# Moving the wait for the second table behind the first scatter of a pair

## The chip, the cores and the metric

The kernel runs on one core of a Trainium2 chip. The metric is the device time of one execution in microseconds (us). The kernel before takes 2610.91 us, the median of three runs (2610.54 to 2617.3).

## The reference

The program computes two layers of a graph network on 3125 nodes with 160 features each and 100,000 edges, with a residual and a layer norm after each. The second layer is the one that matters here:

```python
w = relu(edge_feature @ W_fc1) @ W_fc2              # 224 weights an edge
xs, xv = s[dst], v[dst]                             # gather by dst
tp = concatenate([w0 * xs, w3 * dot(xv, sh1), (w1 * xs) * sh1, w2 * xv, w4 * cross(xv, sh1)])
agg = segment_sum(tp, src, num_segments=N) / 32     # scatter-add by src
out = agg @ W_out + skip                            # then gates, residual, layer norm
```

Here `src` of the edge index is where an edge's message is added to. Several edges of one tile of 128 can have the same target node. The kernel multiplies by `W_out` ahead of the sum, so that a message has 192 numbers (`OW`).

## The kernel before

Edges are cut into 784 tiles of 128 (`TILES`), four tiles a group (196 groups, `NGRP`) and two tiles a pair (392 pairs, `NPAIR`). The first layer takes the first 1060 us or so. Then comes the second layer's loop over the pairs, on five engines at once, coupled by semaphores:

- SP loads the edges' data and windows of node features (`load4`, `load_window`).
- PE gathers node features by a one-hot product (L1118), makes the edge weights (`ps_w`, L1084), multiplies the products by the output weights (`ps_o`, L1094 and L1096) and, two pairs later, adds up those edges of a tile that have one target (`ps_d`, L1105).
- DVE forms the products (`prod`, L1565), finishes the messages (L1572, L1576) and computes the target rows of the scatter (`moved`, L1583, and `sidx`, L1586, which adds to the semaphore `sidx_done`).
- ACT copies `ps_d` into `summed` (L839), a ring of four pairs. Before it writes a slot it waits until both scatters of the pair four back have landed.
- POOL adds each tile of `summed` to a table in HBM by an indirect DMA with addition (L644), two a pair. It issues nothing else in this loop.

There are four tables (`NTAB`). Even pairs use tables 0 and 1, odd pairs tables 2 and 3; so a pair's first scatter goes to table 0 or 2 and its second to table 1 or 3. An adding scatter reads a row and writes it later, so two scatters to one table may not be in flight together: each must wait until the last one into its table, two pairs back, has landed. Its landing adds 16 to the table's semaphore `tab_in[k]`.

In the loop the order on POOL is written out in `scatter`. For one pair the old order is: the wait for the first table, the wait for the second table, the wait for `sidx_done`, an increment of the semaphore `passed`, the first scatter, the second scatter. `since` is a wait that is left out where its count is 0. `settled` is `since` followed, in the loop, by `sem_inc(passed, 1)`; nobody waits for `passed`. In the profile `since` is line L78, the increment L86, the loop's own instructions L97. `steps(pool, NPAIR, scatter, 4, 4)` writes the first four pairs out and runs the others in a loop of four pairs a turn.

When the last scatters have landed, SP loads the four tables in five parts (`load_table`, L568), DVE adds them, PE adds the skip term, and gates, residual and layer norm follow.

Of the kernel before, what the change touches and what calls it, by code (L numbers as in the profile page):

```python
# [74 lines left out]
def since(eng, sem, count):  # L75

    if not isinstance(count, int) or count > 0:
        eng.wait_ge(sem, count)  # L78


def settled(eng, sem, count, passed):


    since(eng, sem, count)
    if not isinstance(count, int):
        eng.sem_inc(passed, 1)  # L86
# [54 lines left out]
def gnn_kernel(nc, t, out):  # L141
    top = ExitStack()
    with top:
# [6 lines left out]
        def sem(ctx, name):  # L150
            return ctx.enter_context(nc.semaphore(name))
# [33 lines left out]
        passed = sem(top, "passed")  # L185
# [16 lines left out]
        with ExitStack() as cs:  # L202
# [133 lines left out]
            tab_in = [sem(cs, f"tab_in{i}") for i in range(NTAB)]  # L336
# [3 lines left out]
            moved_done, sidx_done, rank_set = (sem(cs, n) for n in ("moved_done", "sidx_done", "rank_set"))  # L340
# [243 lines left out]
            def _(pool):  # L584
# [52 lines left out]

                def scatter(u, j, r):
                    into = [(r * 2 + k) % NTAB for k in range(2)]
                    for k in range(2):  # L640
                        since(pool, tab_in[into[k]], 16 * (j * 2 + r // 2))
                    settled(pool, sidx_done, u + 1, passed)
                    for k in range(2):
                        pool.indirect_dma_start(  # L644
                            out=t["tabs"][into[k]],
                            out_offset=bass.IndirectOffsetOnAxis(ap=sidx[:, r, k:k + 1], axis=0),
                            in_=summed[:, r, k, 0:OW], in_offset=None, compute_op=ALU.add,
                        ).then_inc(tab_in[into[k]], 16)
                steps(pool, NPAIR, scatter, 4, 4)

                chained = [0]
# [1139 lines left out]
```

## Time and profile before

| | us |
|---|---|
| median of the runs | 2610.91 |
| profiled execution | 2622.61 |
| its span, first to last instruction | 2620.7 |
| PE busy | 2431.0 (93%) |
| POOL busy | 2006.8 (77%) |
| DVE busy | 1637.9 (62%) |
| ACT busy | 1001.4 (38%) |
| scatters, L644, 784 of them | 1226.6 busy, 280.3 idle before them |

The busy time of POOL for an indirect DMA is the time it works on issuing it; the data moves afterwards. A DMA piece in the chain of waits reaches from the start of the issue to the landing. "Idle before" is the time in which the engine did nothing ahead of an instruction, with the name of what came last before it by the profile. Where several waits stand in a row, that name can be wrong. Register, branch and semaphore instructions (POOLq in the chain) are not counted as busy.

### The profile page before, as it was taken

How to read it: one execution, taken by the hardware profiler on the slowest of the kernel's cores; microseconds unless marked ns; L12 is line 12 of the kernel's file. 1: busy time of each engine (PE TensorE's matmuls, PEld its weight loads, DVE VectorE, ACT ScalarE, POOL GpSimd, SP SyncE). 2: the span in 40 equal slices, each digit the busy share in tenths (PEclk: the TensorE clock that was granted, in tenths of full speed). 3: DMA queues.
4: the chain of work that ended last, by engine and by line, in shares of the span. 5: the costliest groups of instructions: out<-in, count | busy, mean ns of one | idle time of the engine just before them, and what ended most of it. 6: DMA issues, size and time to landing. Idle time of an engine off the chain costs nothing.

```text
span 2620.7 us, 79078 instructions
## 1 busy us (share of the span) xinstructions
PE 2431.0 (93%) x24656; PEld 1890.5 (72%) x24656; DVE 1637.9 (62%) x4537; ACT 1001.4 (38%) x2591; POOL 2006.8 (77%) x1630
## 2 busy tenths in 40 slices
PE   8789898888889898899999999999999999999996
PEld 5445555555455554799999999999888888888882
DVE  4768556565565565466666666666666666666654
ACT  2232333323233322344444444444444444444432
POOL 4767777777777776388888888888888888888884
PEclk6778778878788878799999999999999999999998
DMA  7344444444444444488888888888888888888877
GB/s 225 96 134 129 131 116 133 131 117 131 125 121 128 129 118 121 102 144 143 142 144 139 144 144 142 143 142 144 140 138 143 139 139 143 139 140 140 139 108 197
DMA packets 396790, 357.86 MB, mean 137 GB/s; under 512 B 60784, under 2 KB 347472, under 8 KB 396400
## 3 DMA queue, kind: packets, MB, share of 16 engines
q0 software_dynamic: 150528, 141.40, 37.8%
q1 hardware_dynamic: 241584, 209.82, 28.9%
q10 hardware_dynamic: 4544, 4.93, 0.6%
q8 instruction: 75, 1.23, 0.2%
q14 instruction: 59, 0.48, 0.1%
HBM read 248.16 MB, written 133.44 MB: 146 GB/s over the span
## 4 chain that ended last, share of the span: by engine, by line
POOL 28%; issue 24%; PE 23%; DMA 17%; DVE 5%; SPq 1%; ACT 1%; POOLq 1%; DVEq 0%; ACTq 0%
POOL tab L644 15%; DMA tab<-summed,sidx 12%; POOL gat L626 12%; PE ps_o L1096 3%; DMA gat<-f,gidx 3%; PE ps_w L1084 3%; PE ps_d L1105 2%; PE ps_o L1094 2%; PE ps_w L931 2%; PE ps_x L1118 2%; DVE feats L1409 2%; PE ps_hy L865 1%; PE ps_h L924 1%; PE ps_h L918 1%; PE ps_x L1058 1%
## 5 line engine op out<-in xcount | busy, mean ns | idle before, releaser
L644 POOL DMA_INDIRECT tab<-summed,sidx x784 | 1226.6, 1565 | 280.3 <-issue 210.6
L626 POOL DMA_INDIRECT gat<-f,gidx x784 | 751.2, 958 | 272.6 <-issue 224.6
L1565 DVE TENSOR_TENSOR prod<-ps_w,xg 128x768 f32<-128x768 f32 x392 | 375.5, 958 | 168.2 <-PE ps_w L1084 145.4
L1096 PE MATMUL ps_o<-ro_v,prod 128*128 128x96 f32 x3136 | 479.1, 275 | 0.0
L1096 PEld LDWEIGHTS ps_o<-ro_v,prod 128*128 128x128 f32 x3136 | 414.1, 192 | 0.0
L1084 PE MATMUL ps_w<-hid,wf 64*128 64x128 f32 x4704 | 368.9, 289 | 2.3 <-ACT hid L821 2.0
L1084 PEld LDWEIGHTS ps_w<-hid,wf 64*128 64x128 f32 x4704 | 293.7, 187 | 70.9 <-issue 42.2
L1094 PE MATMUL ps_o<-ro_s,prod 96*128 96x96 f32 x1568 | 330.2, 292 | 13.0 <-DVE msg L1576 12.0
L839 ACT ACTIVATE summed<-ps_d 128x386 f32<-128x386 f32 x392 | 193.0, 492 | 384.5 <-DMA tab<-summed,sidx 311.3
L820 ACT ACTIVATE xg<-ps_x 128x768 f32<-128x768 f32 x392 | 296.3, 808 | 111.4 <-PE ps_x L1118 102.7
L1105 PE MATMUL ps_d<-msg,same 128*128 128x193 f32 x1568 | 333.0, 334 | 3.7 <-ACT summed L839 3.5
L1404 DVE TENSOR_TENSOR feats<-ps_w,gat 128x512 f32<-128x512 f32 x196 | 135.2, 690 | 260.2 <-DMA gat<-f,gidx 131.3
L1094 PEld LDWEIGHTS ps_o<-ro_s,prod 96*128 96x128 f32 x1568 | 235.9, 190 | 62.5 <-issue 19.3
L833 ACT ACTIVATE msg<-ps_o 128x192 f32<-128x192 f32 x392 | 130.3, 332 | 332.3 <-PE ps_o L1096 325.2
L1105 PEld LDWEIGHTS ps_d<-msg,same 128*128 128x128 f32 x1568 | 247.7, 191 | 4.9 <-issue 4.3
L865 PE MATMUL ps_hy<-feats,sel 128*32 128x320 f32 x1568 | 182.8, 545 | 54.8 <-DVE feats L1409 47.6
L1583 DVE SCALAR_TENSOR_TENSOR moved<-summed,rank_i,rel_f 128x2 f32<-128x2 f32 x392 | 86.8, 221 | 216.8 <-ACT summed L839 199.2
L931 PE MATMUL ps_w<-w,h 64*128 64x192 f32 x1568 | 219.6, 405 | 0.0
L759 ACT ACTIVATE parts<-ps_hy 128x320 f32<-128x320 f32 x196 | 85.7, 437 | 337.0 <-PE ps_hy L865 327.6
L1409 DVE TENSOR_TENSOR feats<-ps_w,gat 128x384 f32<-128x384 f32 x392 | 198.4, 548 | 0.0
L1118 PE MATMUL ps_x<-hot,xt 32*128 32x128 f32 x4704 | 187.8, 289 | 3.3 <-DMA xt<-feat 3.3
L1572 DVE TENSOR_TENSOR ash<-ps_o,sh 128x192 f32<-128x192 f32 x392 | 139.1, 355 | 73.7 <-ACT msg L833 67.0
(271 smaller groups left out, 3106.3 us busy)
## 6 DMA issues: line engine op xcount, KB each, us to landing
xt<-in_src_rows SPq DMA_DIRECT2D x196, 256.0 KB
xt<-feat SPq DMA_DIRECT2D x784, 36.0 KB
xt<-in_ea SPq DMA_DIRECT2D x196, 128.0 KB
feat<-xt SPq DMA_DIRECT2D x25, 576.0 KB
hot_dst<-in_dst_rows SPq DMA_DIRECT2D x98, 128.0 KB
gat<-f,gidx POOLq DMA_INDIRECT x784
hot_dir<-sh_rows SPq DMA_DIRECT2D x98, 128.0 KB
xt<-hot_dst SPq DMA_DIRECT2D x196, 64.0 KB
```

The costliest lines, as they stand in the source:

```text
L626: pool.indirect_dma_start(out=gat[:, r % 4, k, :], out_offset=None, in_=t["f0"], in_offset=bass.IndirectOffsetOnAxis(ap=gidx[:, r // 4, at ...
L644: pool.indirect_dma_start(out=t["tabs"][into[k]], out_offset=bass.IndirectOffsetOnAxis(ap=sidx[:, r, k:k + 1], axis=0), in_=summed[:, r, k ...
L820: act.activation(xg[:, r, 2 * i:2 * i + 2, :], ps_x4[:, 2 * i:2 * i + 2, 0:3 * P], ACT.Copy)
L865: last = pe.matmul(ps_p[32 * k:32 * k + 32, 0:FEAT], sel[:, r, k, :, :].rearrange("p w c -> p (w c)"), feats[:, r, k, :], start=True, stop ...
L931: last = pe.matmul(ps_w[r][:, k, 0:192], h2[h:h + S, r, P * (k % 2):P * (k % 2) + P], w3[h:h + S, :], start=True, stop=True)
L1084: last = pe.matmul(ps_w4[:, h, P * c:P * c + P], wf2[rows_h, c, :], hid[rows_h, r // 2, at], start=True, stop=True)
L1094: pe.matmul(ps_o[:, k, 0:96], prod[0:96, ur % 2, k, 0, :], ro_s[0:96, :], start=True, stop=True)
L1096: last = pe.matmul(ps_o[:, k, 96 + 64 * c:192 + 64 * c], prod[:, ur % 2, k, 1 + c, :], ro_v[:, c, :], start=True, stop=True)
L1105: last = pe.matmul(ps_d[:, k, 0:LW], same[:, ur // 2, ur % 2 * 2 + k, :], msg[:, ur % 2, k, :], start=True, stop=True)
L1118: last = pe.matmul(ps_x4[:, k, P * c:P * c + P], tabw[rows_k, r, CHUNK[c]:CHUNK[c] + P], hot[rows_k, r, :], start=True, stop=True)
L1409: last = dve.tensor_tensor(feats[:, h, :, to:to + 96].rearrange("p k (c u) -> p k c u", c=3), ps_w[h][:, :, at:at + V].unsqueeze(2).to_bro ...
L1565: dve.tensor_tensor(prod[:, r % 2, :, :, :].rearrange("p k c e -> p k (c e)"), ps_w4[:, :, 0:3 * P], xg[:, r // 2, r % 2 * 2:r % 2 * 2 + 2 ...
```

## The change

In `scatter` the wait for `sidx_done` comes first, without an increment of `passed`. Each of the two scatters then has the wait for its own table, followed by an increment of `passed`, right ahead of it. So the second table's wait stands between the two scatters, and a pair in the loop makes two increments where it made one.

```diff
                 def scatter(u, j, r):
                     into = [(r * 2 + k) % NTAB for k in range(2)]
+                    pool.wait_ge(sidx_done, u + 1)
                     for k in range(2):
-                        since(pool, tab_in[into[k]], 16 * (j * 2 + r // 2))
-                    settled(pool, sidx_done, u + 1, passed)
-                    for k in range(2):
+                        settled(pool, tab_in[into[k]], 16 * (j * 2 + r // 2), passed)
                         pool.indirect_dma_start(
                             out=t["tabs"][into[k]],
```

## Rows read from the trace of the kernel before

**Rows 1.** The page's costliest groups: busy, mean ns, idle before, releaser.
```profile
L644 POOL DMA_INDIRECT tab<-summed,sidx x784 | 1226.6, 1565 | 280.3 <-issue 210.6
```

**Rows 2.** Chain of waits, 2560 to the end: start us, us, what.
```profile
2569.34 5.99 DMA tab<-summed,sidx
2575.34 0.36 SPq L568
...
2616.36 1.23 ACT xres L851 x3
```

**Rows 3.** Timeline of POOL from 1799 us: start, us, operation, idle before.
```profile
1799.17 1.56 POOL L644 DMA_INDIRECT tab<-summed,sidx  x1 [0.30 <-DMA tab<-summed,sidx]
1801.04 1.56 POOL L644 DMA_INDIRECT tab<-summed,sidx  x1 [0.30 <-issue]
1802.90 1.56 POOL L644 DMA_INDIRECT tab<-summed,sidx  x1 [0.30 <-issue]
...
1836.45 1.68 POOL L644 DMA_INDIRECT tab<-summed,sidx  x1 [0.30 <-issue]
```

**Rows 4.** Busy time of the engines in two stretches of the second layer.
```profile
core 0: us, PE busy (x) PEld busy (x) DVE busy (x) ACT busy (x) POOL busy (x), PEclk, DMA share, GB/s
1193.00:1820.00 627.00, 627.00 (x7091) 567.24 (x7092) 418.87 (x1011) 289.32 (x590) 522.58 (x335) 1.00 0.83 143
1823.00:2540.00 717.00, 703.92 (x7904) 634.41 (x7900) 455.41 (x1128) 317.16 (x659) 586.80 (x377) 1.00 0.82 139
```

**Rows 5.** Line L1586, same stretches: ns min/median/max, first to last start.
```profile
L1586 DVE TENSOR_TENSOR sidx<-moved,src_f x169: 160/161/224, 1193.6 to 1819.6; 128x2 int32<-128x2 f32 x169
L1586 DVE TENSOR_TENSOR sidx<-moved,src_f x188: 160/161/219, 1823.8 to 2537.6; 128x2 int32<-128x2 f32 x188
```

**Rows 6.** Waits of ACT, same stretches: us in total, times, longest.
```profile
ACT summed L839 <- DMA tab<-summed,sidx: 8.0, 12, 1.0
ACT summed L839 <- DMA tab<-summed,sidx: 288.0, 185, 2.8
```

**Rows 7.** Timeline of POOL, 1861 to 1874.
```profile
1861.88 1.55 POOL L644 DMA_INDIRECT tab<-summed,sidx  x1 [0.56 <-issue]
1863.73 1.56 POOL L644 DMA_INDIRECT tab<-summed,sidx  x1 [0.30 <-issue]
...
1870.06 1.55 POOL L644 DMA_INDIRECT tab<-summed,sidx  x1 [1.04 <-DMA tab<-summed,sidx]
```

**Rows 8.** Chain of waits, 1850 to 1880.
```profile
1863.73 5.40 DMA tab<-summed,sidx
1869.17 0.05 issue
1869.22 0.04 POOLq L78
1869.26 0.04 issue
1869.32 0.74 issue
1870.06 1.27 POOL tab L644
```

**Rows 9.** Chain of waits, around 1504 and around 2520.
```profile
1504.03 3.59 DMA tab<-summed,sidx
2520.16 5.39 DMA tab<-summed,sidx
```

**Rows 10.** Timeline of POOL, 1086 to 1100: the loop's first scatters.
```profile
1086.59 1.64 POOL L644 DMA_INDIRECT tab<-summed,sidx  x1 [22.59 <-DVE sidx L1586]
...
1095.24 1.56 POOL L644 DMA_INDIRECT tab<-summed,sidx  x1 [1.19 <-DVE sidx L1586]
```

**Rows 11.** Groups of POOL, the two stretches: count, busy, mean ns, idle before.
```profile
L644 POOL DMA_INDIRECT tab<-summed,sidx x335 | 523.8, 1564 | 104.7 <-issue 85.4 <-DMA tab<-summed,sidx 13.4 <-DVE sidx L1586 5.9
L644 POOL DMA_INDIRECT tab<-summed,sidx x377 | 589.3, 1563 | 130.5 <-issue 107.6 <-DMA tab<-summed,sidx 14.9 <-DVE sidx L1586 8.0
```

**Rows 12.** Waits of POOL for `sidx`, the two stretches.
```profile
POOL tab L644 <- DVE sidx L1586: 5.9, 17, 0.6
POOL tab L644 <- DVE sidx L1586: 8.0, 18, 1.5
```

## The prediction, made before the result was known

> **What bounds the kernel now.** I read the page's list of groups first: the 784 scatters of L644 hold POOL for 1226.6 us with 280.3 us idle before them [rows 1]. The first starts at 1086.59 us [rows 10], and the end of the program hangs on the last: it starts at 2569.34, lands 5.99 us later, and from there the chain runs through table loads and the last tiles to the end [rows 2]. That tail of 51 us does not change. So the question is how fast 392 pairs of scatters go through POOL, and who holds them up.
>
> The timeline of POOL gives the pace when nothing is late: from 1799.17 to 1836.45 twenty scatters, so 37.28 / 20 = 1.864 us each, that is 1.56 us of work and 0.304 us of idle, the same 0.30 inside a pair (where no wait stands) and between pairs (where three waits and an increment stand) [rows 3]. A pair thus costs at least 3.728 us on POOL.
>
> The other candidate is TensorE. The table by stretches shows two regimes: from 1193 to 1820 PE is busy 627.00 of 627.00 us at a granted clock of 1.00, from 1823 to 2540 only 703.92 of 717.00, at the same clock [rows 4]. The supply side can be timed by the target rows, one `sidx` a pair: in the first stretch (1819.6 - 1193.6) / 168 = 3.726 us a pair, in the second (2537.6 - 1823.8) / 187 = 3.817 us [rows 5]. The first figure is TensorE's own pace. The second is slower because it is held back: ACT's copy into `summed`, a ring of four, waited for landed scatters 8.0 us in the first stretch and 288.0 us in the second [rows 6]. So once the ring has filled, the scatters set the pace of everything, 0.09 us a pair above the 3.728 us that POOL needs. What makes that 0.09 is what the change can touch.
>
> **What it is.** In the timeline around 1870, within a few pairs, the idle time is 0.30 before most scatters and 0.56 and 1.04 before two of them (1861.88 and 1870.06), both the first of their pair [rows 7]. The chain of waits tells why: the second scatter of the pair two back, issued at 1863.73, took 5.40 us to land, at 1869.13; two further waits and the increment took until 1869.32, and 0.74 us later the scatter began, 0.93 us after the landing [rows 8]. This is the wait for table 1, which in the old order stands ahead of the scatter into table 0. Its own sum: tables come round every two pairs, so a pair's first scatter is due 4 x 1.864 = 7.456 us after the one two pairs back. The second scatter of that older pair starts 1.864 later, lands L later and costs 0.93 more. It is late when L > 7.456 - 1.864 - 0.93 = 4.66 us. At 1870.06: due 1861.88 + 7.456 = 1869.34, late by 0.72; the row has 1.04 - 0.30 = 0.74. The same view shows L = 3.59 us at 1504 (no stall) and 5.39 at 2520 (a stall) [rows 9].
>
> **The change part by part.** (a) *The wait for table 1 leaves the first scatter.* Then the first scatter waits for its own table: L may be up to 7.456 - 0.93 = 6.53 us before it is late. The longest landing in my rows is 5.99 us [rows 2], so this wait costs nothing while POOL keeps its pace; 0.5 us are left. I have no view that lists the landings of first scatters apart; I take the longest of all as their bound.
>
> (b) *The same wait now stands ahead of the second scatter.* Queued behind it on POOL are that scatter and the next pair; who waits for them are ACT's copy four pairs on and SP's final loads. It is due 7.456 us after its own predecessor, so it has the same 6.53 us. Nothing else is queued between: POOL issues no other DMA in the loop, SP's queue isn't touched.
>
> (c) *One more increment of `passed` a pair in the loop.* Nobody waits for `passed`. An increment with its wait is of the order of the steps at 1869.17 to 1869.32, three in 0.15 us [rows 8], so 0.05 to 0.08 us of POOL's sequencer a pair. Today it hides: the gap between pairs, with three waits and an increment in it, is the same 0.30 as the gap inside [rows 3], so the sequencer does them while the engine works on the scatter before. I take 0. Uncovered it would cost 392 x 0.07 = 27 us; below nothing it can't go.
>
> (d) *The wait for `sidx` comes first instead of last.* The same condition, one pair's order; 0. The ring lets targets run up to four pairs ahead, and the 288.0 us of ACT's waiting [rows 6] say that in the second stretch they do.
>
> **The sum.** Idle before all scatters: 280.3 us [rows 1]. The floor is 784 x 0.304 = 238.3, so 42.0 is excess. The first scatter's 22.59 - 0.30 = 22.3 is the start of the layer, and 1.19 - 0.30 = 0.9 before the fifth waits for the first targets [rows 10]; both stay. That leaves 18.8 us. By stretch: 104.7 - 335 x 0.304 = 2.9 in the first and 130.5 - 377 x 0.304 = 15.9 in the second [rows 11], just where the ring is full. If all of it is the wait for table 1, 18.8 goes. The view puts some to `sidx`: 5.9 and 8.0 us for 17 and 18 waits [rows 12]; less 35 x 0.304, that is 3.3 us, which would stay if the label is right, so 15.5. I doubt the label, since with a full ring the targets are early, but keep it as the near end. Between them I take 17, and of that 1 us less for the plain runs, as follows.
>
> What is late next: with POOL at 3.728 a pair and TensorE at 3.726, supply and scatters are equal within 0.1%. TensorE alone would bring the last targets at 1086.3 + 391 x 3.726 = 2543 us; POOL's last pair would start at 2567.5 - 18.8 = 2548.7. So POOL still ends last, by some 5 us, and the full gain passes. PE would be busy all through, as it is at clock 1.00 in the first stretch [rows 4].
>
> The profiled execution has 2622.61 us, 1.9 over its span, and the median of the runs is 2610.91, so 11.7 less. I can't see where the plain runs save that. [...] I take 16 off the median: **2595 us**.
>
> **A rule that speaks against it.** The Trainium skill, "DMA: Bandwidth & Descriptors", "Anatomy of one DMA", fits a DMA from GpSimd as about 2.0 us plus bytes / 436e3, most of it the wait for the write's receipt. For 128 rows of 768 bytes that would be an estimate of 2.2 us after the 1.56 us of POOL, 3.8 us from the start at most and always the same; then table 1 would never be late and the change would bring 0. The trace has 3.59, 5.39, 5.40 and 5.99 us: the fastest agrees with the rule, the spread above does not, so the measured rows decide and the sum stands.
>
> **Rivals.** *B, the stalls are partly the profile's own.* Gain 7.1, so 2603.8 us. For it: plain runs are 11.7 us faster. Against: nothing ties that to this layer.
>
> *C, no gain, 2611 us.* The late start has a cause that stands in both orders: landings of both tables late together, `sidx`, or, in plain runs, landings that stay under 4.66 us. For it: no row tells the landings of first scatters by themselves, and DMA is 82% busy in the second stretch [rows 4]. Against: a landing late enough for table 0 must exceed 6.53 us and none does. That the change doesn't do what it says belongs here: same 0.3 to 1 us stalls, now before the second scatter. It would need L > 6.53 as well.
>
> *D, slower.* The increment and the wait between the two scatters aren't hidden, because POOL's sequencer can take them up only when the first scatter is off its hands. It decides from the point at which 0.30 us no longer covers them: then 0.07 us on each of 392 pairs, 27 us, against the 16 gained, so 2622 us. Against: the 0.30 between pairs; also the 0.74 us from increment to start [rows 8] is shorter than a scatter's 1.56.
>
> **How the numbers follow.** Forecast (gain 12 to 19): 0.58. B (gain 4 to 12): 0.22, half of it beyond the bound. C: 0.13. D: 0.07. About 0.3% is what a measurement of this kernel can tell, 7.8 us, so faster means below 2603.1: 0.58 + 0.11 = 0.69; same 0.11 + 0.13 = 0.24; slower 0.07. The range goes from 2590 (18.8 gained from the fastest plain run, a little more) to 2606, which holds the forecast and nearly all of B, 0.8 together.
>
> **What would show it.** After: the idle before L644 in the second stretch falls from 130.5 to about 115 us, all gaps at 0.30; ACT's wait for landed scatters shrinks much below 288 us, since the ring fills late or never; `sidx` comes every 3.73 us in both stretches; PE is busy all of the second. Wrong for (a) or (b): gaps of 0.4 to 1 us before second scatters, or at the same places as now. Wrong for (c): a gap of 0.35 or more inside every pair. Wrong for the passing on: all gaps at 0.30 and the time unchanged.

## The result

The changed kernel takes 2605.49 us, the median of 11 runs (2599.07 to 2607.49), against 2610.91 us for the kernel before (11 runs, 2604.42 to 2617.3). The ratio is 0.9975 with a 95% interval of 0.9967 to 0.9983: faster by about 6 us, where 16 were forecast. The profiled executions differ by more: 2622.61 us before, 2606.77 after.

The profile after, first the page's group for the scatters (now L643), then the groups of POOL in the two stretches of [rows 11], and the engines in the second stretch. Columns as in the rows of before.

```profile
L643 POOL DMA_INDIRECT tab<-summed,sidx x784 | 1224.1, 1561 | 261.7 <-issue 178.8
```

```profile
L643 POOL DMA_INDIRECT tab<-summed,sidx x336 | 524.4, 1561 | 102.9 <-issue 85.9 <-DMA tab<-summed,sidx 10.9 <-DVE sidx L1585 6.1
L643 POOL DMA_INDIRECT tab<-summed,sidx x385 | 601.2, 1562 | 117.2 <-issue 74.6 <-DMA tab<-summed,sidx 35.6 <-DVE sidx L1585 7.0
```

```profile
1823.00:2540.00 717.00, 715.71 (x8051) 647.10 (x8050) 478.81 (x1157) 329.30 (x672) 600.10 (x385) 1.00 0.82 141
```

In the second stretch POOL issues 385 scatters where it issued 377 [rows 11], with 117.2 us idle, which is 385 x 0.304: no excess. PE is busy 715.71 of 717 us instead of 703.92 [rows 4]. The timeline of POOL at the place of [rows 7] shows the even pace; of two scatters in a row one is the first of its pair, and both have 0.30 us:

```profile
1862.96 1.56 POOL L643 DMA_INDIRECT tab<-summed,sidx  x1 [0.30 <-DMA tab<-summed,sidx]
1864.82 1.56 POOL L643 DMA_INDIRECT tab<-summed,sidx  x1 [0.30 <-issue]
```

The targets and ACT's waits for landed scatters in the second stretch, which answer to [rows 5] and [rows 6]:

```profile
L1585 DVE TENSOR_TENSOR sidx<-moved,src_f x194: 160/160/164, 1823.7 to 2539.9; 128x2 int32<-128x2 f32 x194
```

```profile
ACT summed L838 <- PE ps_d L1104: 77.6, 193, 0.5
ACT summed L838 <- DMA tab<-summed,sidx: 0.4, 1, 0.4
```

288.0 us of waiting for landed scatters [rows 6] have become 0.4. ACT now waits for PE, and the ring of four pairs isn't full in this stretch. TensorE and POOL run at nearly one pace: a target comes every (2539.9 - 1823.7) / 193 = 3.711 us, and POOL, with 0.304 us ahead of each scatter, needs 3.728 us a pair.

Between these two traces the sum closes. From the first scatter's start to the last one's it takes 1462.3 us (1091.1 to 2553.4) against 1482.7 (1086.6 to 2569.3): 20.4 less. Of these, 18.0 are idle time (280.3 - 261.7, less the 0.6 by which the idle ahead of the first scatter differs, 22.59 and 21.97), and 2.5 are shorter scatters, 1226.6 - 1224.1. The first scatter starts 4.5 us later. The change touches no instruction ahead of it, so I take this for the spread of the first layer; the traces below bear on it and don't settle it. That leaves 15.9, and the spans differ by 2620.7 - 2604.9 = 15.8.

### The profile page after: what moved, and what is told of

Its sections match the earlier page's. It is cut to its first block, busy times and chain, and to the rows that moved or that the text cites. A ratio compares the mean times of both kernels' runs of the same rounds, so it can differ in the third digit from the quotient of the medians.

```text
span 2604.9 us, 79078 instructions
## 1 busy us (share of the span) xinstructions
PE 2434.1 (93%) x24656; PEld 1893.9 (73%) x24656; DVE 1647.2 (63%) x4537; ACT 1007.6 (39%) x2591; POOL 2006.7 (77%) x1630
## 4 chain that ended last, share of the span: by engine, by line
PE 69%; POOL 10%; issue 8%; DVE 6%; DMA 4%; ACT 1%; SPq 1%; DVEq 0%; ACTq 0%; POOLq 0%
PE ps_o L1095 13%; PE ps_w L1083 13%; PE ps_d L1104 10%; PE ps_o L1093 9%; POOL gat L626 9%; PE ps_x L1117 7%; PE ps_x L1057 3%; PE ps_w L930 3%; DMA gat<-f,gidx 3%; PE ps_hy L864 2%; DVE feats L1408 2%; PE ps_h L923 2%; PE ps_h L917 1%; PE ps_pg L879 1%; DMA tab<-summed,sidx 1%
## 5 line engine op out<-in xcount | busy, mean ns | idle before, releaser
L643 POOL DMA_INDIRECT tab<-summed,sidx x784 | 1224.1, 1561 | 261.7 <-issue 178.8
L923 PE MATMUL ps_h<-h,w 128*128 128x256 f32 x392 | 173.5, 532 | 0.5 <-ACT h L764 0.5
```

Source lines behind the costliest of these rows:

```text
L643: pool.indirect_dma_start(out=t["tabs"][into[k]], out_offset=bass.IndirectOffsetOnAxis(ap=sidx[:, r, k:k + 1], axis=0), in_=summed[:, r, k ...
```

## The experiments

The question is the size. A set, below, is a group of runs made together on one chip, with runs of the kernel before among them. The forecast rested on one trace; the timed runs gained a third of it. Theory S: the late starts come once the ring is full, which happens at another pair in each execution, so their number varies. Theory F: their number is fixed, and the first layer or the tail makes the difference. Theory L, on the cause of the late landings: SP's load of the group's source rows (256 KB) lengthens the landing of the scatter that it falls on.

**Traces of both kernels again.** No edit.

> The kernel before, traced once more. The first trace of it had a span of 2620.7 us, more than any of its eleven timed runs (2604.42 to 2617.3), and 18.8 us of late starts in the scatters. Theory S (the number of late starts differs from run to run, and the first trace had more than usual): here the time is near 2611, and the excess idle ahead of the scatters after the fifth is about 7 to 10 us instead of 18.8, with the first layer as long as before. Theory F (the late starts are the same in every run, and the first layer or the tail makes the difference between runs): the excess is again 17 to 20 us and the first scatter starts some 5 to 10 us earlier or later than 1086.6.

> The changed kernel, traced once more. Both theories: excess idle ahead of the scatters after the fifth about 1 us, the time from the first scatter to the last 1462 to 1465 us, as in its first trace (1463.8). Theory F adds that only the start of the first scatter moves with the total.

> A third trace of the kernel before. Theory S: the excess idle ahead of the scatters after the fifth is small (under 0.7 us in 28 pairs) while the targets are less than about 6 us ahead of their scatter, and 1 to 2.5 us in 28 pairs once they are 7 us ahead (the ring is full). In all 5 to 19 us, and the loop from first to last scatter takes 1464 us plus this excess and a few us of longer scatters. Theory F (a fixed number): 18 us again.

> A fourth trace of the same kernel on the same chip. As before_3; theory S expects another excess than in before_3 (another pair from which the ring is full), theory F the same one within 1 us.

The line of L644 (before) or L643 (after) in each trace, from the view by tile; the two times are the starts of the first and the last scatter:

| trace | profiled, us | first, us | last, us | between | idle before scatters, less 238.3 and what is ahead of the first and fifth |
|---|---|---|---|---|---|
| before, first trace | 2622.61 | 1086.6 | 2569.3 | 1482.7 | 18.8 |
| before_2 | 2619.01 | 1090.5 | 2566.2 | 1475.7 | 12 |
| before_3 | 2622.90 | 1084.6 | 2569.4 | 1484.8 | 21 |
| before_4 | 2624.21 | 1091.0 | 2569.8 | 1478.8 | 14.5 |
| after, first trace | 2606.77 | 1091.1 | 2553.4 | 1462.3 | 1.3 |
| after_2 | 2607.80 | 1091.4 | 2554.1 | 1462.7 | 1.6 |

The loop of the changed kernel is the same to 0.4 us (start to start it takes 1462.3 us in the first trace, not the 1463.8 that the expectation names). That of the kernel before varies by 9 us, and so do its late starts, 12 to 21 us: S, not F. But F has a part too: the first scatter's start moves by 6 us between the traces of the kernel before. When the late starts begin can be read in the first stretch (1193 to 1820). Here are before_2 and then before_3, each with its group of POOL and ACT's wait:

```profile
L644 POOL DMA_INDIRECT tab<-summed,sidx x336 | 525.5, 1564 | 103.8 <-issue 88.0 <-DMA tab<-summed,sidx 12.5 <-DVE sidx L1586 3.3
ACT summed L839 <- DMA tab<-summed,sidx: 3.7, 8, 0.5
```

```profile
L644 POOL DMA_INDIRECT tab<-summed,sidx x332 | 519.9, 1566 | 107.6 <-issue 88.7 <-DMA tab<-summed,sidx 12.9 <-DVE sidx L1586 6.0
ACT summed L839 <- DMA tab<-summed,sidx: 75.7, 52, 2.3
```

In before_2 ACT hardly waits and the excess is 103.8 - 336 x 0.304 = 1.7 us. In before_3 the ring has filled within the stretch (75.7 us of waiting) and the excess is 107.6 - 332 x 0.304 = 6.7 us.

**Each half of the change alone.** In sidx_first both table waits stay ahead of both scatters:

```diff
+                    pool.wait_ge(sidx_done, u + 1)
+                    since(pool, tab_in[into[0]], 16 * (j * 2 + r // 2))
+                    settled(pool, tab_in[into[1]], 16 * (j * 2 + r // 2), passed)
                     for k in range(2):
-                        since(pool, tab_in[into[k]], 16 * (j * 2 + r // 2))
-                    settled(pool, sidx_done, u + 1, passed)
-                    for k in range(2):
```

> Only the wait for the targets is moved to the front; both tables' waits still stand ahead of both scatters, with one increment. My theory (the wait for table 1 ahead of the first scatter is the whole cause): same as before, ratio 1.000 +- 0.001, late starts of 0.4 to 1 us at first scatters of a pair still there in the trace. Rival (the order of the target wait matters): as the changed kernel, ratio 0.9975.

In table_behind the target wait stays behind the first table's, and only the second table's moves:

```diff
                     for k in range(2):
-                        since(pool, tab_in[into[k]], 16 * (j * 2 + r // 2))
+                    since(pool, tab_in[into[0]], 16 * (j * 2 + r // 2))
                     settled(pool, sidx_done, u + 1, passed)
                     for k in range(2):
+                        if k == 1:
+                            settled(pool, tab_in[into[1]], 16 * (j * 2 + r // 2), passed)
```

> The old order, except that the wait for table 1 stands between the two scatters, with its own increment; the target wait stays behind the wait for table 0. My theory: as the changed kernel, ratio 0.9975 (0.9965 to 0.9985), excess idle about 1 us. Rival (the order of the target wait matters): ratio 1.000. If the added increment cost anything inside a pair, the gap ahead of second scatters would read 0.35 us or more instead of 0.30.

> The changed kernel beside the kernel before once more. Theory S: the changed kernel at 2602 to 2607 us whatever the set. Where before is near 2610, ratio 0.9975 +- 0.001; where before is near 2621, ratio 0.992 to 0.994.

> The variant with the target wait still behind the first table's wait, beside the changed kernel on one chip: the same as the changed kernel, ratio to it within 0.001.

In the first set the kernel before took 2621.64 us. sidx_first took 2614.49, ratio 0.9977 (0.9964 to 0.9991), and table_behind 2602.64, ratio 0.9924 (0.9907 to 0.9940). In a later set the kernel before took 2625.14 us, the changed kernel 2607.24 (0.9934, 0.9917 to 0.9952) and table_behind 2605.67 (0.9928, 0.9909 to 0.9947), so these two can't be told apart. The move of table 1's wait carries the gain. The order of the target wait alone does bring something, 7.2 us in this set, against my expectation of none. The groups of POOL, first of sidx_first in the second stretch, then of table_behind over the whole span:

```profile
L644 POOL DMA_INDIRECT tab<-summed,sidx x381 | 597.1, 1567 | 121.8 <-issue 94.1 <-DMA tab<-summed,sidx 23.5 <-DVE sidx L1586 4.3
```

```profile
L645 POOL DMA_INDIRECT tab<-summed,sidx x784 | 1224.5, 1562 | 262.6 <-issue 186.4 <-DMA tab<-summed,sidx 40.8 <-DVE sidx L1587 35.4
```

sidx_first still has late starts, 121.8 - 381 x 0.304 = 6.0 us in a stretch where the traces of the kernel before have 9 to 16. The targets are short only at the loop's start: the fifth scatter has 0.70 us idle before it with the target wait in front, and 1.19 [rows 10] or 1.16 with it behind. That a smaller delay there lets the ring fill later would explain sidx_first; there is one trace of it, so this is argued and not shown. Once table 1's wait is out of the way it makes no difference. In table_behind as in the changed kernel the gap inside a pair stays 0.30: the added increment costs nothing.

**Filling the ring on purpose.** POOL is held once, ahead of its first scatter, in the old and in the new order:

```diff
+                    if isinstance(u, int) and u == 0:
+                        pool.memset(tabs_w[:, :, :, :, :], 0.0).then_inc(held, 1)
+                        pool.wait_ge(held, 1)
```

> The old order, with POOL held back once by a memset of about 9.7 us right ahead of its first scatter, so that the ring of four pairs is full from the start. Theory S: from then on every stretch of 28 pairs has about 2.2 us of late starts, 14 x 2.2 = 30 us in all, and the loop from first to last scatter takes 1461.4 + 4 + 30 = about 1495 us; the time is near 2610 + 9 + 30 - 10 = 2632 to 2642 us, 10 to 20 us over the kernel before beyond the 9.7 us of the memset. Rival (late starts come at random, whatever the ring): only the memset is added, +9.7 us, and the excess stays at 8 to 19 us.

> The new order with the same memset of about 9.7 us ahead of the first scatter. Theory S: the ring is full all through, but no start is late, since a landing may take 6.5 us; the loop takes 1462 to 1466 us and the time is that of the changed kernel plus the memset, 2605 + 9 = 2612 to 2616 us. Rival (a full ring costs in the new order too): loop 1475 us or more, 2625 us or more.

> The changed kernel, timed beside the kernel before. Theory S (how many pairs start late varies from run to run and from one set of runs to the next, since the late starts come only once the ring is full, and that happens at another pair each time): the changed kernel is again near 2603 to 2607 us with little spread, the kernel before is anywhere between 2608 and 2625, so the ratio is between 0.992 and 0.998. Rival (the gain is a fixed 5 to 6 us): ratio 0.9975 +- 0.001 in this set too.

All in one set, where the kernel before took 2608.62 us (23 runs) and the changed one 2603.52 (ratio 0.9976, 0.9964 to 0.9988). before_held took 2625.29 us (1.0063, 1.0044 to 1.0083) and after_held 2614.83 (1.0013, 1.0002 to 1.0024). The memset is this row of before_held:

```profile
1084.64 9.71 POOL L645 MEMSET tabs<- 128x11520 f32 x1 [19.94 <-DVE sidx L1590]
```

The groups of POOL over the whole span, before_held and then after_held:

```profile
L648 POOL DMA_INDIRECT tab<-summed,sidx x784 | 1223.7, 1561 | 254.7 <-issue 210.6 <-DMA tab<-summed,sidx 37.0 <-DVE sidx L1590 6.9
```

```profile
L647 POOL DMA_INDIRECT tab<-summed,sidx x784 | 1226.9, 1565 | 238.9 <-issue 139.0 <-DMA tab<-summed,sidx 96.5 <-DVE sidx L1589 3.0
```

The idle time ahead of the first scatter belongs to the memset now, so the excess is 254.7 - 238.3 = 16.4 us in the old order and 0.6 in the new one. The 16.4 us alone don't speak for theory S: they lie in the 8 to 19 us that the rival allowed, and the kernel without the hold has 12 to 22 us. What speaks for it is where they lie. This is before_held in the first stretch (1193 to 1820):

```profile
L648 POOL DMA_INDIRECT tab<-summed,sidx x333 | 519.6, 1560 | 109.5 <-issue 90.4 <-DMA tab<-summed,sidx 15.0 <-DVE sidx L1590 4.1
```

ACT waits 245.4 us for landed scatters there, where it waited 8.0 [rows 6], and the excess is 109.5 - 333 x 0.304 = 8.3 us, where the seven traces without the hold have 1.7 to 6.9 (2.9 in the first). So late starts come with a full ring, and only where table 1's wait stands in front. In the old order the hold costs 2625.29 - 2608.62 = 16.7 us, in the new one 2614.83 - 2603.52 = 11.3, of which the memset takes 9.7 in both. The direction is as expected. The size is half: I had taken 30 us of late starts and a time of 2632 to 2642 us from the rate of the first trace. This trace has late starts at a lower rate, even with a ring that is full from the first pair.

**What makes a landing late.** SP's queue in the trace of before tells a first part. The load of the source rows (L383) and the window loads (L544), near the three scatters of [rows 8] and [rows 9]:

```profile
1504.64 1.84 SPq L544 DMA_DIRECT2D xt<-feat  x4
1506.66 0.35 SPq L383 DMA_DIRECT2D xt<-in_src_rows  x1
```

```profile
1862.33 1.84 SPq L544 DMA_DIRECT2D xt<-feat  x4
1864.36 0.35 SPq L383 DMA_DIRECT2D xt<-in_src_rows  x1
```

```profile
2520.46 0.35 SPq L383 DMA_DIRECT2D xt<-in_src_rows  x1
```

The scatters that took 5.40 and 5.39 us were issued at 1863.73 and 2520.16, 0.6 and 0.3 us ahead of the source rows' load. The one that took 3.59 us was issued at 1504.03, 0.6 us ahead of the window loads and 2.6 us ahead of the source rows. First try: the load in two halves, one ahead of the window loads, in the held kernel.

```diff
                     if runs(g + 2, NGRP):
                         load_hot(g + 2, r)
+                    if not isinstance(g, int) or g > 0:
+                        load_src(g, r, 0)
                     if runs(g + 1, NGRP):
                         load_window(g + 1, 1 - r)
                     if not isinstance(g, int) or g > 0:
-                        load_src(g, r)
+                        load_src(g, r, 1)
```

> As before_held, but the load of the group's source rows (256 KB spread over the partitions, once every two pairs) goes out as two halves of 128 KB, one ahead of the window loads and one behind them. In two traces the second scatter of a pair took longest to land (4.6 to 5.0 us instead of 3.6 to 4.0) where this load was issued 0.4 us behind its start. Theory L (this load lengthens the landing): the late starts fall from about 30 us to under 12, the time is at least 15 us below before_held. Rival (the window loads or the scatters themselves do): late starts stay above 20 us and the time within 6 us of before_held.

2704.45 us, ratio 1.0368 (1.0347 to 1.0390), 79 us over before_held. The group of POOL over the whole span:

```profile
L652 POOL DMA_INDIRECT tab<-summed,sidx x784 | 1246.8, 1590 | 303.8 <-issue 235.1 <-DMA tab<-summed,sidx 58.2 <-DVE sidx L1594 10.3
```

The late starts rose to 303.8 - 238.3 = 65.5 us and each scatter takes 1590 ns instead of 1561. By its own condition theory L fell here, and so did its rival, which wanted the time within 6 us of before_held. But one piece more on the queue every group is no smaller load, so it doesn't tell what the load does; why this order costs 79 us stays open. Landings did get longer: read from the updates of the four table semaphores in the traces, 269 of the 784 took over 4.66 us, against 106 in before_held. Second try: take the load away. The equality test of a tile then works on old rows, so the target rows had to be fixed, which needs a control (held_fixed: fixed rows, load as before). Both kernels leave out the true sums of the second layer.

```diff
-                        dve.tensor_tensor(sidx[:, r, :], moved[:, r % 2, :], src_f[:, two], ALU.add)
+                        dve.tensor_tensor(sidx[:, r, :], fixed[:, :], fixed[:, :], ALU.add)
```

and in held_fixed_light for every group from the third on:

```diff
-                    sp.dma_start(src_bc[:, r, :, :].rearrange("p k e -> p (k e)"),
-                                 t["src_rows"][bass.ds(g, 1), :].to_broadcast([P, GE]))
+                        sp.dma_start(src_bc[:, r, 0, 0:8],
+                                     t["src_rows"][bass.ds(g, 1), 0:8].to_broadcast([P, 8]))
```

> The control for held_fixed_light: before_held, with the scatters' target rows replaced by fixed distinct rows (24 times the lane), so the result of the second layer is left out in this respect. Excess idle 12 to 20 us as in before_held (16.0 us) if target rows don't matter; time 2620 to 2632 us.

> As held_fixed, and the load of the group's source rows (256 KB every two pairs) is cut to 4 KB after the first two groups, which leaves out the test for equal targets. Theory L (this load lengthens the landing of the scatter that it falls on): no landing above 4.7 us at the place of second scatters, excess idle under 2 us against 12 to 20 us in held_fixed, time at least 10 us below it. Rival (the window loads, issued just ahead of it, do it, or nothing on SP's queue does): excess within 4 us of held_fixed.

The groups of POOL over the whole span, held_fixed and then held_fixed_light:

```profile
L652 POOL DMA_INDIRECT tab<-summed,sidx x784 | 1225.2, 1563 | 266.7 <-issue 217.1 <-DMA tab<-summed,sidx 31.0 <-DVE sidx L1594 18.3
```

```profile
L656 POOL DMA_INDIRECT tab<-summed,sidx x784 | 1223.1, 1560 | 238.9 <-issue 162.4 <-DMA tab<-summed,sidx 74.0 <-DVE sidx L1598 2.1
```

Excess 28.4 us with the load and 0.6 without, 2637.87 against 2615.39 us, in the old order with the ring full. The window loads were still there. The landings tell the same, read as above: of the 392 second scatters 111 took over 4.66 us in held_fixed, and in held_fixed_light one, the last of the loop, which nobody follows. So this load makes the late landings; the split only failed to make it smaller. Each of the two is a single execution, but the step of 27.8 us is beyond the 12 to 22 us over which the kernel before varies. The control's 28.4 us lie above the 12 to 20 I expected; whether the fixed rows or the other set makes that isn't shown.

The same count settles the slack of the new order. In the trace of before 82 second scatters took over 4.66 us, in after_held 141, and in these two traces and in that of the changed kernel none of the 784 took over 6.53 us. after_held has more long landings than the kernel before and an excess of only 0.6 us.

**Traces in other sets.** The last three traces of the kernel before were to find an execution near 2610 us. Late starts are reckoned as in the first table.

> A fifth trace of the kernel before. If the kernel before runs near 2610 in this set (as in the timed runs of the result), theory S expects an excess of 4 to 10 us here, with the targets 7 us ahead only late in the loop or with 1 us in 28 pairs instead of 2. If it runs near 2621 (as in one set so far), an excess of 12 to 21 us. Rival (the sets differ in the first layer or elsewhere): an excess of 12 to 21 us in either case, with the first scatter some 10 us earlier where the total is 2610.

> A sixth trace of the kernel before, with a round of timed runs. If this set runs near 2610 us: theory S expects an excess of 4 to 10 us ahead of the scatters after the fifth, rival 12 to 21 us with the difference in the first layer (first scatter before 1080 us). If it runs near 2621 us: 12 to 21 us, which says nothing new on the fast sets.

> A seventh trace of the kernel before. In a set near 2610 us: theory S expects 4 to 10 us of late starts after the fifth scatter, and about 1.1 us in 28 pairs while the ring is full (as before_held had in such a set); the rival 12 to 21 us. In a set near 2621 us: 12 to 21 us.

| trace | profiled, us | first, us | last, us | between | late starts, us |
|---|---|---|---|---|---|
| before_5 | 2627.52 | 1093.5 | 2574.5 | 1481.0 | 17.1 |
| before_6 | 2624.57 | 1083.8 | 2570.5 | 1486.7 | 21.8 |
| before_7 | 2616.50 | 1081.8 | 2562.3 | 1480.5 | 16.6 |
| after_timed | 2610.74 | 1094.1 | 2556.4 | 1462.3 | 1.3 |
| after_set_3 | 2606.49 | 1089.6 | 2553.3 | 1463.7 | 1.6 |

None did: all seven traces of the kernel before are of 2616.50 to 2627.52 us. Their loops take 1481.5 us in the mean (1475.7 to 1486.7), the four of the changed kernel 1462.8 (1462.3 to 1463.7): 18.7 us less. The first scatter comes at 1087.4 us in the mean before (1081.8 to 1093.5) and at 1091.6 after (1089.6 to 1094.1); the spread is too wide to say whether the 4.2 us are more than chance. The profiled times differ by 2622.5 - 2608.0 = 14.5 us in the mean. Beside before_6 the same kernel was timed twice more, with medians of 2617.26 and 2619.42 us, so that set isn't near 2610 either.

## Why the prediction was right in its mechanism and wrong in its size

**Right.** What bounds the loop; the wait for table 1 as the cause; that neither table's own wait is ever late (no excess in any stretch after the loop's start); that the increment is hidden; that TensorE and POOL then run at nearly equal pace (3.711 and 3.728 us a pair, where the forecast had 3.726 for TensorE); that the gain passes to the end one for one. The sum of 18.8 us of late starts, read from one trace, is near what the loops differ by, 18.7 us over seven and four traces. That it is so near is partly luck: the late starts themselves are 12 to 21.8 us in seven traces, 17.4 in the mean, against 1.4 after; the rest of the 18.7 is scatters that are 2.3 us shorter in sum and 0.5 us less idle time ahead of the fifth, which I had put down as staying. Between the first two traces 17.5 us of late starts went, which lies between the two ends of 15.5 and 18.8. Of the 3.3 us that the view put to `sidx` at most 1.3 stayed: from 42.0 us of excess before to 261.7 - 238.3 = 23.4 after, where 21.7 and 0.4 lie ahead of the first and the fifth scatter, so 1.3 are left. With a row of waits the name in that view was only that of the last event.

**Wrong: the step from the trace to the median.** It read "I take 16 off the median". The term that failed is the late starts of one traced execution: put at 17 us for the median run, less 1 us "for the plain runs", where the medians show 5.4. The traced execution, 2622.61 us, lay above all eleven timed runs (2604.42 to 2617.3); I had three of them, saw the 11.7 us, got 18.8 - 11.7 = 7.1 as the gain if the timed runs save it all in these stalls, and gave that, rival B, 0.22. That is the rival that came true in size: 5.4 us by the medians, about 6.5 by the ratio. Its stated cause, that the profile itself makes the stalls, isn't shown, and two sets speak against it: the traced executions of before_held and before_5 took 2625.34 and 2627.52 us with 16.4 and 17.1 us of late starts, and the medians of the timed runs beside them were 2625.29 and 2625.14. In three sets the kernel before had medians of 2610.91, 2608.62 and 2625.14 us, the changed one 2605.49, 2603.52 and 2607.24: gains of 5.4, 5.1 and 17.9 us. With table_behind beside the kernel before it was 19.0. What moves from set to set is mostly the old order: its five medians lie between 2608.62 and 2625.14 us. The first trace looks like an execution of one of the sets above 2620, carried to the timed runs of a set near 2610; what makes the sets differ isn't known.

**What I had missed in the profile.** The first stretch of the same trace has 2.9 us of late starts and the second 15.9 [rows 11], with the ring empty and full [rows 6]. I used this to say where the gain lies, and not to ask how stable it is. The switch comes at another pair each time, as before_2 and before_3 show; that it hangs on how SP's load falls among the scatters is my reading and not tested. A cost that starts at such a point can't be carried from one execution to the median.

**Still open.** Whether the kernel before has fewer late starts in the sets near 2610 us. For it: with the ring full all through, before_held had 16.4 us in such a set against 28.4 in held_fixed in another; half of that, for a ring that fills half way, would be 8 us by my estimate. The timed runs of that set fit: the two held kernels differ by 2625.29 - 2614.83 = 10.5 us, those without the hold by 5.1. Against: before_7 ran on the chip of that set and had the usual loop, 1480.5 us, in an execution of 2616.50. No execution below 2616 us was traced. The first layer's part in it is open too; its end moves by 12 us.

## What to carry to other kernels

Where one engine issues several transfers in a turn, put each one's wait right ahead of it: a wait that stands ahead of an earlier transfer takes the time between the two out of its own slack. Here that was 1.86 us, which turned a slack that no landing used up (6.5 us) into one that 82 of 392 did (4.7 us). And before the excess of one trace is carried to the median, look whether it is spread evenly: if it begins at some point of the run, two or three more traces tell more than any further reading of the first.

## What the runs showed of the hardware

The landing of a 96 KB adding scatter took 3.6 to 5.4 us inside the loop in the rows shown, and what stretched it was one 256 KB load on SP's queue, issued 0.3 to 0.6 us behind it. The four window loads of 36 KB, issued from 0.6 us after the start of a scatter that landed in 3.59 us, did not. The Trainium skill, "DMA: Bandwidth & Descriptors", "Issuing engines are not separate DMA queues", says that transfers issued from different engines interleave on the same 16 DMA engines. The pair held_fixed and held_fixed_light agrees: a load on SP's queue decided 27.8 us of POOL's idle time.

From the end of a late table wait to the start of the scatter it takes 0.7 us of POOL [rows 8]. With the waits in time the gap between scatters is 0.30 us whatever stands in it: nothing, one wait and an increment, two waits and an increment, or three waits and an increment.
